# Attention with relative positions on one core: a group's result stores issued by GpSimd's queue in place of SyncE's

**Profiler page.** How to read it: one execution, slowest core, us unless ns; L and a number is a source line. 1 busy time by engine, 2 the same in 40 slices (tenths; PEclk the granted TensorE clock), 3 DMA queues, 4 the chain that set the end, 5 groups by cost and what they waited for, 6 DMA issues and landing times. The chain is left out here.

```text
span 5683.4 us, 214700 instructions
## 1 busy us (share of the span) xinstructions
PE 3479.5 (61%) x90020; PEld 2850.7 (50%) x90020; DVE 3134.8 (55%) x3712; ACT 2304.2 (41%) x2601; POOL 201.2 (4%) x212
## 2 busy tenths in 40 slices
PE   4756540566666666666666666666666566666742
PEld 2334330455556554555555555555555455555632
DVE  4655427655555555555555565555556655555632
ACT  1112111444444444444444444444445444444520
POOL 0112220000000000000000000000000000000000
PEclk9877765778888877788888777888887778888876
DMA  5651122432323223322232233322223222223233
GB/s 106 156 149 59 49 91 77 126 82 77 81 81 82 81 79 85 83 79 80 77 81 80 80 84 83 82 79 79 79 80 81 81 80 78 80 79 80 77 90 118
DMA packets 617267, 487.99 MB, mean 86 GB/s; under 512 B 253750, under 2 KB 486447, under 8 KB 615941
## 3 DMA queue, kind: packets, MB, share of 16 engines
q1 hardware_dynamic: 608902, 461.89, 30.1%
q0 software_dynamic: 3072, 6.10, 0.3%
q10 hardware_dynamic: 4224, 4.19, 0.2%
HBM read 397.16 MB, written 77.23 MB: 83 GB/s over the span
## 5 line engine op out<-in xcount | busy, mean ns | idle before, releaser
L1258 DVE TENSOR_TENSOR mxr<-mxr,slots 128x1024 f32<-128x1024 f32 x896 | 1096.6, 1224 | 1532.8 <-ACT slots L1196 1516.7
L1196 ACT ACTIVATE slots<-spp 128x1024 f32<-128x1024 f32 x1024 | 1034.1, 1023 | 1695.8 <-PE spp L980 1688.8
L980 PE MATMUL spp<-qst,kt 102*128 102x64 bf16 x16384 | 824.4, 204 | 1254.9 <-DMA kt<-in_sel 992.5
L980 PEld LDWEIGHTS spp<-qst,kt 102*128 102x128 bf16 x16384 | 652.7, 104 | 1483.0 <-issue 1255.4
L1269 DVE TENSOR_TENSOR slots<-slots,mb 128x1024 f32<-128x1024 f32 x960 | 1138.7, 1219 | 16.1 <-ACT slots L1196 16.0
L1200 ACT ACTIVATE slots<-slots 128x1024 f32<-128x1024 f32 x1024 | 1058.9, 1050 | 209.4 <-DVE slots L1269 204.8
L989 PE MATMUL spp<-qbd,tks 128*128 128x64 f16 x23040 | 871.4, 201 | 18.4 <-issue 18.2
L989 PEld LDWEIGHTS spp<-qbd,tks 128*128 128x128 f16 x23040 | 822.6, 103 | 22.2 <-issue 20.8
L1028 PE MATMUL pvps<-slots,vt 128*17 128x128 f32 x16384 | 740.5, 299 | 114.5 <-issue 103.1
L1020 PE MATMUL ro<-tvs,slots 128*32 128x64 f32 x30720 | 611.7, 233 | 220.8 <-ACT slots L1200 112.2
L1020 PEld LDWEIGHTS ro<-tvs,slots 128*32 128x32 f32 x30720 | 513.5, 118 | 282.4 <-issue 258.7
(11 more groups left out here) (167 smaller groups left out, 2194.5 us busy)
## 6 DMA issues: line engine op xcount, KB each, us to landing
kt<-k_parts SPq DMA_DIRECT2D x1024, 192.0 KB
vt<-v_rows SPq DMA_DIRECT2D x1024, 68.0 KB, 1.9
qbd<-q_pair SPq DMA_DIRECT2D x128, 256.0 KB
kt<-in_sel SPq DMA_DIRECT2D x1024, 12.0 KB
relative_sums<-rsum SPq DMA_DIRECT2D x1024, 4.0 KB
v_rows<-vs SPq DMA_DIRECT2D x48, 272.0 KB, 3.6
q_parts<-part SPq DMA_DIRECT2D x96, 128.0 KB, 2.0
k_parts<-part SPq DMA_DIRECT2D x96, 128.0 KB, 2.0
```

The costliest lines, as they stand in the source:

```text
L980: last = nc.tensor.matmul(out[:, half, :, h, :], kt[:, m % NK, h * P:(h + 1) * P], qst[:, g2, h * P + half * 64:h * P + half * 64 + 64], s ...
L1196: nc.scalar.activation(slot(g2, SCORE[m]), spp[:, m % 2], ACT.Copy).then_inc(S["stored"], 1)
L1258: nc.vector.tensor_tensor(mx[:], mx[:], slot(g2, SCORE[m]), ALU.max).then_inc(S["mxd"], 1)
```

**Timings so far.**

| | before |
|---|---|
| median of 3 runs | 5686.95 us |
| the profiled execution: its own time, its span | 5685.41 us, 5683.4 us |
| TensorE busy (matmul) | 3479.5 us, 61% |
| VectorE busy | 3134.8 us, 55% |
| ScalarE busy | 2304.2 us, 41% |
| GpSimd busy | 201.2 us, 4% |
| granted TensorE clock, mean | 0.798 |
| queue of SyncE (q1) | 608902 packets, 461.89 MB, 30.1% of 16 DMA engines |

**Computes.**

```python
def attention(x, Wq, bq, Wk, bk, Wv, bv, Wo, bo, relative_k, relative_v):   # x: 2 x 2048 x 256, 16 heads of 16
    Q, K, V = heads(x @ Wq.T + bq), heads(x @ Wk.T + bk), heads(x @ Wv.T + bv)
    rel_pos = jnp.arange(L)[None, :] - jnp.arange(L)[:, None] + (MAX_LEN - 1)  # MAX_LEN 256, clipped by indexing
    scores = jnp.einsum('bhld,bhrd->bhlr', Q, K) * scale
    scores = scores + jnp.einsum('bhld,lrd->bhlr', Q, relative_k[rel_pos])
    attn = softmax(scores)
    out = jnp.einsum('bhlr,bhrd->bhld', attn, V)
    out = out + jnp.einsum('bhlr,lrd->bhld', attn, relative_v[rel_pos])
    return out.transpose(0, 2, 1, 3).reshape(B, L, D) @ Wo.T + bo

xn = layernorm(x)
s = attention(xn, ...)
g = silu(ffn_block(xn, ...))      # a second attention and eight experts, in phases ahead of the change
return x + s * g
```

**Modification.** In `phase_attend` the function `store` moves from SyncE's program to GpSimd's, which had none in this phase. GpSimd loops over the groups, issues the same 17 transfers, waits until all have landed and then raises a new semaphore `outfree` by one; VectorE and ScalarE wait on `outfree` where they waited on `otout`. The semaphore for the landed stores is no longer among those that start at START. In `phase_out` one semaphore (`rden`) is merged into another (`normed`); the same waits remain.

```diff
--- before.py
+++ after.py
@@ -957,7 +957,8 @@
 
     S = {n: sem("f_" + n) for n in (
         "tables split k0 k1 k2 k3 q0 q1 qbd_load0 qbd_load1 qbd v0 v1 v2 v3 scored stored "
-        "mxd turned mcol mbp mb sub prob used rsum pvs pvq pvt otout").split()}
+        "mxd turned mcol mbp mb sub prob used rsum pvs pvq pvt outfree").split()}
+    otout = sem("f_otout")
 
     def slot(g2, k):
 
@@ -1112,15 +1113,6 @@
                 if more and m + 2 < NI:
                     load_key(gg + 1, (gg + 1) % NI, m + 2, START + (gg + 1) * NI + m + 3 - NK)
 
-            def store(gg):
-                sp.wait_ge(S["rsum"], START + gg * 4 + 4)
-                for c in range(4):
-                    for l in range(4):
-                        dst = bass.AP(dr["rel"].tensor, gg * (P * P) + (4 * c + l) * P, [[DK, HH], [DK * P, 8], [1, DK]])
-                        sp.dma_start(dst, rsum[32 * c + l:32 * c + 32:4]).then_inc(S["otout"], 16)
-                sp.wait_ge(S["pvt"], START + gg + 1)
-                sp.dma_start(dr["pv"][ds(gg, 1)].rearrange("g p n -> p (g n)"), pvt[:]).then_inc(S["otout"], 16)
-
             def head(gg, g2, ahead):
                 for m in range(HEAD):
                     if m == 0 and ahead:
@@ -1137,7 +1129,6 @@
                     load_tile(gg, m, ahead)
                 if ahead:
                     head(gg + 1, 1 - g2, ahead - 1)
-                store(gg)
 
             HEAD = 7
             load_q(0, 0)
@@ -1150,8 +1141,6 @@
                 body(t * 2 + 1, 1, 3)
             for gg in range(NG - 4, NG):
                 body(gg, gg % 2, NG - 1 - gg)
-            sp.wait_ge(S["otout"], START + 272 * NG)
-
         @block.tensor
         def _(pe):
             pe.wait_ge(S["tables"], START + 16 * 11)
@@ -1213,7 +1202,7 @@
 
             def sums_turned(gg):
                 act.wait_ge(S["pvq"], START + gg + 1)
-                act.wait_ge(S["otout"], START + gg * 272)
+                act.wait_ge(S["outfree"], START + gg)
                 nc.scalar.activation(pvt[:], tps[:, 0:2].rearrange("p q l -> p (q l)"), ACT.Copy).then_inc(S["pvt"], 1)
 
             def body(gg, g2, ahead):
@@ -1246,6 +1235,23 @@
             exps(0, 0, 0)
             over_groups(act, body)
 
+        @block.gpsimd
+        def _(pool):
+            def store(gg):
+                pool.wait_ge(S["rsum"], START + gg * 4 + 4)
+                for c in range(4):
+                    for l in range(4):
+                        dst = bass.AP(dr["rel"].tensor, gg * (P * P) + (4 * c + l) * P, [[DK, HH], [DK * P, 8], [1, DK]])
+                        pool.dma_start(dst, rsum[32 * c + l:32 * c + 32:4]).then_inc(otout, 16)
+                pool.wait_ge(S["pvt"], START + gg + 1)
+                pool.dma_start(dr["pv"][ds(gg, 1)].rearrange("g p n -> p (g n)"), pvt[:]).then_inc(otout, 16)
+
+            with pool.Fori(0, NG) as gg:
+                store(gg)
+                pool.wait_ge(otout, gg * 272 + 272)
+                pool.sem_inc(S["outfree"], 1)
+            pool.wait_ge(otout, 272 * NG)
+
         @block.vector
         def _(dve):
             def running_max(g, g2, m):
@@ -1283,7 +1289,7 @@
             def relative_out(gg):
 
                 dve.wait_ge(S["used"], START + (gg + 1) * NI)
-                dve.wait_ge(S["otout"], START + gg * 272)
+                dve.wait_ge(S["outfree"], START + gg)
                 nc.vector.tensor_scalar(rsum[:], ro[:, :, 0, :], own[:, 0:1], None, ALU.mult).then_inc(S["rsum"], 1)
                 for j in range(1, 4):
                     dve.wait_ge(S["rsum"], START + gg * 4 + j)
@@ -1340,7 +1346,7 @@
     x, g, y = sb("x6", [P, 2, CH, D]), sb("g6", [P, 2, CH, D]), sb("y6", [P, 2, CH, D])
     pp = ps("p6", [P, CH, 512])
     tp = ps("t6", [P, 2, CH * P])
-    S = {n: sem("g_" + n) for n in "weights load0 load1 added rden normed turned evac proj biased gated out store0 store1".split()}
+    S = {n: sem("g_" + n) for n in "weights load0 load1 added normed turned evac proj biased gated out store0 store1".split()}
     xv, gv, ov = (t.rearrange("(c a p) n -> p c a n", a=CH, p=P) for t in (ins["x"], dr["g"], ins["out"]))
 
     with nc.Block() as block:
@@ -1378,7 +1384,7 @@
 
             def turn(ch):
                 u = ch % 2
-                pe.wait_ge(S["normed"], ch + 1)
+                pe.wait_ge(S["normed"], 2 * ch + 2)
                 for k in range(2):
                     if ch:
                         pe.wait_ge(S["evac"], 2 * (ch - 1) + k + 1)
@@ -1407,8 +1413,8 @@
                 u = ch % 2
                 dve.wait_ge(S["added"], ch + 1)
                 nc.vector.reciprocal(rden[:, u].rearrange("p a f h -> p (a f h)").unsqueeze(2),
-                                     pv[:, u].rearrange("p a f h d -> p (a f h) d")[:, :, DK:DK + 1]).then_inc(S["rden"], 1)
-                dve.wait_ge(S["rden"], ch + 1)
+                                     pv[:, u].rearrange("p a f h d -> p (a f h) d")[:, :, DK:DK + 1]).then_inc(S["normed"], 1)
+                dve.wait_ge(S["normed"], 2 * ch + 1)
                 flat = num[:, u].rearrange("p a f h d -> p (a f h) d")
                 nc.vector.tensor_tensor(flat, flat, rden[:, u].rearrange("p a f h -> p (a f h)").unsqueeze(2).to_broadcast([P, CH * 2 * HH, DK]),
                                         ALU.mult).then_inc(S["normed"], 1)
```

**Effect.** The kernel now needs 14.2% less time.

The changed kernel took 4878.22 us (median of four runs, 4865.93 to 4896.73) beside 5690.32 us before (5682.66 to 5694.18): a ratio of 0.8577, 95% interval 0.8548 to 0.8606, so 812 us less. The forecast was 4789 us with a range of 4710 to 4900. The profiled executions have spans of 5683.4 and 4895.0 us, 788.4 us apart.

What follows compares the result with a forecast made beforehand. No engine was taken to be full: a key tile late behind SyncE's store burst bounds each attention group. 5687 us, less 788 of waiting and 120 from the clock, plus 10 for new waits, gives 4789 us, range 4710 to 4900.

Steps and rivals of the forecast that it cites:

- the hole would go, and nothing behind it would take its place: Attention phase: TensorE's whole 788 us of waiting for key tiles goes, as ScalarE and VectorE have nothing to catch up on.
- the chain "stores issue, selector rows issue late, TensorE idle 10.42 us": One group: SyncE's 16 stores issue for 14.85 us, selector rows issue at 2538.68 us, TensorE starts at 2540.56 us.
- 17 stores at 17 us: GpSimd in the attention phase: issuing a group's stores takes an estimated 17 us plus landing, within a group of 51 us.
- The way that the prediction saw to a slower kernel: GpSimd needs over 3.9 us per store and VectorE waits every group; at 4 us, 5800 us; chance of slower 0.03.
- The clock term: TensorE's matmuls in the attention phase run at a higher granted clock without the wait: 90 to 140 us less, 120 taken.
- The allowance for new waits: Attention phase: smaller waits on loads or stores that come up instead, 10 to 20 us in all, 10 in the sum.
- The two terms: The gain from a higher granted clock, 120 us, and the addition for smaller new waits, 10 us.
- the 5687 us of the sum: Time of the kernel before, from which the forecast subtracts 788 and 120 us and to which it adds 10.
- groups of 66 us and of 51.5 after: Attention phase: a group of 66 us shortens to about 51.5, above TensorE's 43 and VectorE's 38 us of work.
- the loads would "run on": SyncE's queue: with the stores out of its program order, loads are no longer held up and the 788 us wait goes.

**Why the prediction was right, and where it was too generous.**

**The main cause.** SyncE issues loads and stores in program order, and the 16 small stores of a group took it 14.85 us in one burst. The key tile behind them came late, and TensorE stood still (the hole) for 12.7 us in each of 62 groups, 788.2 us in all. With the stores on GpSimd's queue this wait is 33.2 us, 755 us less, where the two profiled executions are 788.4 us apart. With all 64 KB of the sums written by one issue on SyncE, at the old place, the kernel took 0.8627 of the time before. The change took 0.8577. So it is the time to issue 16 transfers, and neither the bytes, nor the 64-byte pieces, nor the choice of GpSimd; and almost two thirds of the gain is the burst's place in front of the loads, as the run with all stores dealt out shows (below).

**That the hole would go, and nothing behind it would take its place.** The prediction read the hole from the chain "stores issue, selector rows issue late, TensorE idle 10.42 us" and took all of it off. That held for 755 of the 788 us. With eight of the sixteen stores put back in a burst of 7.60 us, the wait was 255.7 us, 4.0 us each time, and the kernel took 0.9009 of before: half the burst leaves a third of the hole, as it should if the loads run some 3 us ahead. With the stores on GpSimd held back to about their old time the kernel took 0.8603, so their earlier start is not the cause.

**GpSimd's side.** The prediction put 17 stores at 17 us, by GpSimd's indirect DMAs at 1.008 us each; it took 11.5 us for all 17, in a group of 57, and neither VectorE nor ScalarE shows a wait for it. The way that the prediction saw to a slower kernel needed over 3.9 us per store; a small one took GpSimd 563 ns. The Trainium skill, DMA: Bandwidth & Descriptors, section "Rules for kernel authors", says of spreading DMAs over the issuing engines that it brings no bandwidth and only saves sequencer issue time. The trace agrees: what left SyncE's queue is 14.85 us of issues in a group. The Trainium skill, on the same page, section "Issuing engine by pattern", assigns a simple store to SyncE as the generally faster path; for the issue of these stores of 8 partitions the measurement differs, 0.93 us from one to the next on SyncE (14.85 us for 16) and 0.66 us on GpSimd (4.62 us for 7).

**The clock term was mis-sized.** The step "without the hole 1.5 to 2.3 us less per group" entered the sum as 120 us. It was read from one group, where the same 48 matmuls took 2.75 us right after the hole and 1.58 us later. Over the span the same 90020 matmuls took 3479.5 us before and 3390.9 us after: 88.6 us. The granted clock's mean in 2000 to 3000 us rose from 0.82 to 0.88. The work at the lower level (1.2 GHz, a granted clock of 0.50) does not vanish with the hole. Before, the clock was 0.50 in 2542 to 2545 us, behind the hole, but also 0.51 in 2512 to 2515 us, after 3 us in which TensorE was busy for 0.21. In the changed kernel such a stretch is still there: 0.50 in 2548 to 2551 us, after 6 us in which TensorE was busy for 1.75, as it waited 3.54 us for ScalarE's exponentials and 2.20 us with no releaser shown:

```profile
2544.04 0.32 PE L1021 MATMUL ro<-tvs,slots 128*32 128x64 f32 x8 [3.54 <-ACT slots L1189]
2546.57 1.72 PE L1021 MATMUL ro<-tvs,slots 128*32 128x64 f32 x56 [2.20 <-issue]
```

**The allowance for new waits was mis-sized too.** The prediction allowed 10 to 20 us, and its sum took 10. TensorE's wait for the key tile kept 33.2 us, and its other waits grew by about 55 us net (755 + 88.6 less 788.4), most in two lines with no releaser shown, from 103.1 to 133.6 us and from 18.2 to 38.3 us. They don't come from GpSimd: with one issue on SyncE and GpSimd idle they were 136.1 and 37.5 us. Nor does the end of the hole alone bring them: with eight of the small stores dealt out among SyncE's loads, where the hole is gone as well, they were 100.8 and 19.4 us. What they wait for is open, as no trace names it. The two terms were 31 and 78 us too favourable, 110 us together. That is the distance from the forecast to the profiled execution, 4895 us, but for the 4 us by which the execution profiled before lies under the 5687 us of the sum; the profiled execution is the slowest of four, and their median is 89 us above the forecast.

**A group's length was wrong.** The prediction spoke of groups of 66 us and of 51.5 after. In 2000 to 3000 us the mean is 70.3 us before and 57.2 after, from the starts of the turned maxima; they alternate, 62 to 67 and 73 to 78 us before, with holes of about 10 and 15 us. The sum went by the number of waits, not by this length, and so did not suffer.

**What the prediction did not see.** It said that the loads would "run on", without asking how much of SyncE's time the loads use. With all 17 stores kept on SyncE but dealt out among the loads, the kernel took 0.9089 of before, and the queue waited for TensorE only 84 of 1000 us, beside 288 in the changed kernel. With eight dealt out it took 0.8645. The burst explains almost two thirds of the gain. The rest came only with fewer issues on the queue; that it needs them is not shown, as the 17 were dealt out unevenly (up to two in a step, none in the first four) and the queue still had waits of up to 10.3 us.

**What to carry to other kernels.**

Look at a queue's issues in program order: a burst of small transfers delayed the loads behind it by its own length, less the lead that the loads had, however small the bytes. Count issues, not bytes, and then compare the issue time of all in a period with the period: here eight stores dealt out between the loads were nearly free (0.8645 beside 0.8577), where the queue still waited 181 of 1000 us, and 17 were not (0.9089), where it waited 84. An idle engine's queue (0.8577), or one larger issue (0.8627), takes away the burst and the issue time at once.

**What was not expected of the hardware.**

- A store of 64 KB from 128 partitions in 64-byte pieces took SyncE's queue 0.43 us to issue, and a store of 4 KB from 8 partitions about 0.7 us: the small one cost more.
- GpSimd's queue issued the same small stores faster than SyncE's, 0.66 against 0.93 us from one to the next.
